# A graph network kernel: adjacency counts from blocks of four destinations, one-hots made eight blocks at a time, and a flat attention loop

### Which function is being tuned?

```python
# L0: mean of edge features per node, then an MLP with layer norm and PReLU
agg = segment_sum(edge_attr, dst) / max(cnt, 1)
h = concat([x, agg]) @ W1 + b1
h = layer_norm(h) * gamma + beta
h = where(h >= 0, h, prelu_a * h) @ W2 + b2
# L1: three steps of symmetric propagation
for _ in range(3):
    x = 0.5 * segment_sum((x * norm_out)[src], dst) * norm_in + 0.5 * h0
x @ W.T
# L2: attention over edges, 8 heads
score = exp(clip(sum(K[src] * Q[dst]) / sqrt(16), -5, 5))
segment_sum(V[src] * score, dst) / (segment_sum(score, dst) + 1e-6)
# L3: edge and neighbour sums, then an MLP
```

### Which lines change?

- Blocks of 4 destinations with up to 128 edges replace blocks of 8 with up to 256, so 32 counts of 196 columns stand in place of 16 pairs of 392.
- The one-hots of 8 blocks are made in one instruction per table. Both tables and the one-hots are laid out with two blocks side by side, so the innermost run has two elements. All one-hots of a window have a buffer of their own.
- An eviction still takes 784 counts, now of four blocks.
- Gamma, beta and the slope of PReLU are applied by ScalarE (two activations for each half) as it takes the transposed hidden row out of PSUM, and VectorE combines the results in one step; the biases are added as three bf16 parts.
- The tables are made in two halves; the second is made by VectorE after the second window.
- L0's two chains of VectorE steps take turns, with a few large instructions between them.
- Attention is written out for all 49 windows, and ScalarE makes the gather indices of window w+2 before the standard deviation and `transposed_onehot`.

```diff
-BN, BT = 8, 2
+BN = 4
-BR = BT * P // ROW
+BR = P // ROW
-RING = 4
+QB = 8
+EV = 4
...
 def attention(eng, body):
-    for w in range(5):
-        body(W(0, w, 0), W(0, w - 1, 0) if w else None, None, 0, 2)
-    with eng.Fori(0, 5) as i:
-        for h in range(8):
-            body(W(i, 5 + h, 8), W(i, 4 + h, 8), W(i, h // 4, 2), h % 4, 2)
-    for h in range(4):
-        w = 45 + h
-        body(W(0, w, 0), W(0, w - 1, 0), W(0, 10, 0), h, min(2, NW - 1 - w))
+    for w in range(NW):
+        c = (w - 5) // CHUNK_W
+        body(W(0, w, 0), W(0, w - 1, 0) if w else None, W(0, c, 0) if w >= 5 else None, (w - 5) % CHUNK_W, min(2, NW - 1 - w))
...
@@ ScalarE
             def l0(w, e, f, summed=True):
                 if f is not None:
                     act.wait_ge(s_tp, f.v * 3 + 3 if e is None else e.v * 3 + 1)
-                    copy(hT[:, :, :], psB[:, 0:2 * P].rearrange("p (a n) -> p a n", n=P)).then_inc(s_tc, 1)
+                    act.wait_ge(s_hT, f.v + 1)
+                    for a in range(2):
+                        h = psB[:, a * P:(a + 1) * P]
+                        nc.scalar.activation(hp[:, a, :], h, ACT.Relu, bias=beta[:, a:a + 1], scale=gamma[:, a:a + 1]).then_inc(s_half, 1)
+                        nc.scalar.activation(hn[:, a, :], h, ACT.Identity, bias=beta_n[:, a:a + 1], scale=gamma_n[:, a:a + 1]).then_inc(s_half, 1)
...
+                    if f is not None and q == 4:
                         std_of(f.v * 2 + 2)
-                    if e is not None and q == 4:
-                        std_of(e.v * 2 + 1)
+                    if e is not None and q == 5:
+                        hidden_std(e.v * 2 + 1)
...
             def l2(w, e, c, j, ahead):
...
+                if ahead == 2:
+                    indices(w.plus(2))
                 if e is not None:
                     std_of(VAR2 + e.v + 1)
                 if ahead:
                     transposed_onehot(w.plus(1))
-                if ahead == 2:
-                    indices(w.plus(2))
...
@@ VectorE
+            def transposed_hidden(f):
+                dve.wait_ge(s_half, f.v * 4 + 4)
+                V.scalar_tensor_tensor(hT[:, :, :], hp[:, :, :], pos[:, :], hn[:, :, :], ALU.mult, ALU.add).then_inc(s_hT, 1)
+
+            def lo_onehots(w, q):
+                at = w.v * WB + q * QB
+                dve.wait_ge(s_blk, w.v * (WB // EV) + (q + 1) * (QB // EV))
+                V.tensor_tensor(loh[:, q * QB // 2:(q + 1) * QB // 2, :, :],
+                                lo_t[:, bass.ds(at, QB)].rearrange("p (b t) -> p b t", t=2).unsqueeze(2).to_broadcast([P, QB // 2, P, 2]),
+                                rep_lo[:, :, :].unsqueeze(1).to_broadcast([P, QB // 2, P, 2]), ALU.is_equal).then_inc(s_coh, 1)
+
+            def comb_onehots(w, q):
...
+            def l0(w, e, f, link, hidden):
...
+                batch(lo_onehots, 0)
+                batch(comb_onehots, 0)
+                if f is not None:
+                    transposed_hidden(f)
+                batch(lo_onehots, 1)
+                batch(comb_onehots, 1)
                 if w is not None:
                     dve.wait_ge(s_edge, w.v + 1)
                     onehot(w, iota_f[:, :]).then_inc(s_oh0, 1)
...
+                step(ends)
+                step(hid)
+                step(ends)
+                step(hid)
+                batch(lo_onehots, 2)
+                step(ends)
+                step(hid)
+                batch(comb_onehots, 2)
+                step(ends)
+                batch(lo_onehots, 3)
+                step(hid)
+                step(ends)
+                step(hid)
+                step(ends)
+                step(ends)
+                batch(comb_onehots, 3)
...
@@ TensorE
                     if w is not None:
-                        if b % 2 == 0:
-                            pe.wait_ge(s_evac, w.v * (WB // 2) + b // 2 + 1)
-                        pe.wait_ge(s_coh, w.v * (WB + 2) + b + 1 + (b // 8 + 1))
-                        for t in range(BT):
-                            m = mm(pair[(b // 2) % 2][:, b % 2, 0:BW], loh[:, b // 8, :, (b % 8) * BT + t], coh[:, b % RING, t, :],
-                                   start=(t == 0), stop=(t == BT - 1))
-                        m.then_inc(s_blk, 1)
+                        if b % EV == 0:
+                            pe.wait_ge(s_evac, w.v * (WB // EV) + b // EV + 1)
+                        if b % QB == 0:
+                            pe.wait_ge(s_coh, w.v * (2 * NQ) + 2 * (b // QB + 1))
+                        at = b % 2 * 256
+                        m = mm(pair[(b // EV) % 2][:, b // 2 % 2, at:at + BW], loh[:, b // 2, :, b % 2], coh[:, b // 2, :, b % 2],
+                               start=True, stop=True)
+                        if b % EV == EV - 1:
+                            m.then_inc(s_blk, 1)
```

More of the change, by code:

```diff
@@ L53 @@
 ROW = 32
-BR = BT * P // ROW
+BR = P // ROW
 ER = -(-E // ROW) + BR
-CW = 7
-NCH = NW // CW
-CB = CW * WB
-RING = 4
+CB = 112
+NCH = NB // CB
+HALF = NCH // 2
+QB = 8
+NQ = WB // QB
+EV = 4
 ZS = 64.0
-FAR = 1024.0
+FAR = 8192.0
 RW = -(-E // CHUNK)
@@ L146, in skewed, with skewed_twice @@
     body(None, W(0, NW - 1, 0))
-def skewed_twice(eng, body):
+def skewed_twice(eng, body, tables, tables_ready=None):
     body(W(0, 0, 0), None, None)
     body(W(0, 1, 0), W(0, 0, 0), None)
-    with eng.Fori(0, (NW - 3) // 2) as i:
+    tables()
+    body(W(0, 2, 0), W(0, 1, 0), W(0, 0, 0))
+    body(W(0, 3, 0), W(0, 2, 0), W(0, 1, 0))
+    if tables_ready is not None:
+        tables_ready()
+    with eng.Fori(0, (NW - 5) // 2) as i:
         for h in range(2):
-            body(W(i, h + 2, 2), W(i, h + 1, 2), W(i, h, 2))
+            body(W(i, h + 4, 2), W(i, h + 3, 2), W(i, h + 2, 2))
     body(W(0, NW - 1, 0), W(0, NW - 2, 0), W(0, NW - 3, 0))
@@ L309, in build @@
         need, at = carve(r_zq, at, (RW + 1,))
[L311 to L314, removed]
+        w1a, w1b, hbuf, hneg = (r_l0[:, D2 * i:D2 * i + D2] for i in range(4))
+        w2a, w2b = (r_l0[:, 4 * D2 + D * i:4 * D2 + D * i + D] for i in range(2))
+        hT = r_l0[:, 5 * D2:6 * D2].rearrange("p (a n) -> p a n", n=P)
+        hn, at = carve(r_l0, 6 * D2, (2, P))
+        hp, at = carve(r_l0, at, (2, P))
+        assert at <= K * P + D
+        bias, at = carve(r_l0, 6 * D2, (D2 + D,), F32, 3)
+        rest, at = carve(r_l0, at, (D2 + D,), F32, 3)
+        assert at <= K * P + D
+        part_a, _ = carve(r_l0, 2 * D2, (D2 + D,), BF16, 3)
+        part_b, _ = carve(r_l0, 3 * D2, (D2 + D,), BF16, 3)
         src_all = sb("src_all", [P, NW, K], I32)
@@ L325, in build @@
         iota_f = sb("iota_f", [P, P])
-        iota_b = sb("iota_b", [P, BW], F16)
+        gamma = sb("gamma", [P, 2])
+        beta = sb("beta", [P, 2])
+        gamma_n = sb("gamma_n", [P, 2])
+        beta_n = sb("beta_n", [P, 2])
+        pos = sb("pos", [P, 1])
+        bias3 = sb("bias3", [3, D2 + D], BF16)
+        ones3 = sb("ones3", [3, P], BF16)
+        stats_h = sb("stats_h", [P, 6])
+        mv_h = sb("mv_h", [P, 2])
+        std_h = sb("std_h", [P, 1])
+        rstd_h = sb("rstd_h", [P, 1])
         ident = sb("ident", [P, P])
@@ L397, in build @@
         s_first = sem("first_edges_ready"); s_offw = sem("offsets_written"); s_offr = sem("block_offsets_loaded")
-        s_rowi = sem("block_rows_ready"); s_pack = sem("block_edges_gathered")
+        s_rowi = sem("block_rows_ready"); s_pack = [sem(f"block_edges_gathered{i}") for i in range(2)]
         s_comb = sem("block_tables_ready"); s_ct = sem("block_tables_transposed"); s_ctc = sem("block_tables_copied")
@@ L698, in _, with copy_tables @@
             copy(tot[:, :], psB[0:NW, 0:WB]).then_inc(s_totc, 1)
[L699 to L704, removed]
             act.wait_ge(s_clip, 1)
             nc.scalar.activation(clip[:, :, :], clip[:, :, :], ACT.Sqrt).then_inc(s_sqrt, 1)
+            def copy_tables(half):
+                for n, (table, a, b) in enumerate(TABLE_COPIES):
+                    act.wait_ge(s_ct, half * 4 + n + 1)
+                    at = (half * HALF + a) * CB
+                    copy((comb_t, lo_t)[table][:, at:at + (b - a) * CB], (psA if n % 2 == 0 else acc[:, 0, :])[:, 0:(b - a) * CB]).then_inc(s_ctc, 1)
+            copy_tables(0)
             act.wait_ge(s_fold, 1)
@@ L743, in l0 @@
                     act.wait_ge(s_abf, w.v + 1)
-                for q in range(WB // 2):
-                    if e is not None and q == 2:
-                        act.wait_ge(s_mm, e.v * 2 + 1)
+                for q in range(WB // EV):
+                    if e is not None and q == 1:
+                        act.wait_ge(s_mm, e.v + 1)
                         copy(hneg, psA[:, D2:2 * D2]).then_inc(s_xw, 1)
@@ L926, in _ @@
             setup(V.scalar_tensor_tensor(over[0:CB, 0:NCH], blk_row[:, :], -float(ROW), blk_end[:, :], ALU.mult, ALU.add))
[L927 removed]
+            setup(V.tensor_scalar(over[0:CB, 0:NCH], over[0:CB, 0:NCH], float(P), None, ALU.is_gt))
```

(172 more changed lines are left out.)

211 lines of the change are left out of this document (68 added, 143 removed).

### What does the profiler show before the change?

How to read it: one execution, slowest core, us unless ns; L and a number is a source line. 1 busy time by engine, 2 the same in 40 slices (tenths; PEclk the granted TensorE clock), 3 DMA queues, 4 the chain that set the end, 5 groups by cost and what they waited for, 6 DMA issues and landing times.

```text
span 3229.2 us, 58849 instructions
## 1 busy us (share of the span) xinstructions
PE 2696.8 (84%) x19240; PEld 2074.3 (64%) x19240; DVE 2169.9 (67%) x5361; ACT 996.3 (31%) x1518; POOL 968.4 (30%) x1006
## 2 busy tenths in 40 slices
PE   7756888888888899999999996577777877778778
PEld 7654666666666688888877774555555555555554
DVE  8768999999999533233344444567676776767775
ACT  0003444544544200000001111444344443444444
POOL 1460000000000000000000003777777676767750
PEclk9999999999999999999999997789999999999998
DMA  3115444444444588888866664466666565656654
GB/s 82 12 20 136 165 166 163 162 173 173 172 160 166 221 300 301 294 300 300 300 248 239 238 243 141 135 185 201 191 194 206 183 196 185 191 183 204 197 172 140
DMA packets 212761, 616.39 MB, mean 191 GB/s; under 512 B 53614, under 2 KB 144962, under 8 KB 181276
## 3 DMA queue, kind: packets, MB, share of 16 engines
q1 hardware_dynamic: 159100, 433.26, 38.9%
q0 software_dynamic: 46480, 123.70, 12.4%
q10 hardware_dynamic: 7056, 57.81, 5.1%
HBM read 526.13 MB, written 89.38 MB: 191 GB/s over the span
## 4 chain that ended last, share of the span: by engine, by line
PE 53%; DVE 18%; ACT 12%; issue 9%; POOL 6%; DVEq 1%; DMA 1%; ACTq 0%; POOLq 0%; SPq 0%
PE acc L1576 21%; PE pair L1610 6%; ACT r_l L775 6%; PE pair L1549 6%; DVE r_rows L1071 4%; PE acc L1534 4%; DVE sc L1150 4%; PE pair L1627 3%; POOL r_st L627 3%; ACT r_l L777 3%; POOL r_rows L655 2%; ACT L720 2%; DVE r_rows L1148 2%; PE psA L1473 1%; PE psA L1599 1%
## 5 line engine op out<-in xcount | busy, mean ns | idle before, releaser
L655 POOL DMA_INDIRECT r_rows<-kv_tab,idx_cur x882 | 835.7, 947 | 310.3 <-issue 265.9
L1576 PE MATMUL acc<-r_zq,r_rows 128*128 128x256 f16 x7203 | 820.3, 273 | 6.4 <-DVE r_zq L987 6.4
L1576 PEld LDWEIGHTS acc<-r_zq,r_rows 128*128 128x128 bf16 x7203 | 710.0, 99 | 105.2 <-issue 10.8
L637 POOL DMA_DIRECT2D kv_tab<-store x49 | 26.5, 542 | 1695.8 <-DVE store L1098 1661.0
L1549 PE MATMUL pair<-r_rows 128*128 128x392 bf16 x1568 | 360.9, 347 | 99.6 <-DVE r_rows L1071 80.2
L1071 DVE TENSOR_SCALAR r_rows<-iota_b,comb_cur 128x392 bf16<-128x392 f16 x1568 | 429.9, 316 | 2.3 <-PE pair L1549 2.2
L1610 PE MATMUL pair<-r_zq,r_l 128*128 (+1 forms) x1764 | 251.9, 301 | 180.7 <-DVE r_rows L1148 108.9
L725 ACT CAST r_zq<-pair 128x784 bf16<-128x784 f32 x392 | 315.1, 815 | 214.2 <-PE pair L1549 213.6
L1610 PEld LDWEIGHTS pair<-r_zq,r_l 128*128 128x128 f32 x1764 | 229.1, 209 | 213.3 <-DVE r_rows L1148 99.2
L1627 PE MATMUL pair<-r_oh,r_w 128*128 128x512 bf16 (+1 forms) x1716 | 365.9, 369 | 0.0
L1549 PEld LDWEIGHTS pair<-r_rows 128*128 128x128 bf16 x1568 | 189.8, 150 | 245.3 <-DVE r_rows L1071 219.2
(11 more groups left out here) (214 smaller groups left out, 3164.1 us busy)
## 6 DMA issues: line engine op xcount, KB each, us to landing
r_rows<-adj SPq DMA_DIRECT2D x147, 1568.0 KB, 6.9
adj<-r_zq SPq DMA_DIRECT2D x49, 1568.0 KB, 5.1
r_oh<-adj SPq DMA_DIRECT2D x132, 512.0 KB
r_rows<-in_edge_attr ACTq DMA_DIRECT2D x49, 1152.0 KB, 5.1
r_tab<-drow_tab SPq DMA_DIRECT2D x49, 576.0 KB, 4.4
r_rows<-kv_tab,idx_cur POOLq DMA_INDIRECT x882, 2.8
r_rows<-adj SPq DMA_DIRECT2D x12, 640.0 KB, 4.5
kv_tab<-store POOLq DMA_DIRECT2D x49, 128.0 KB, 6.1
```

What stands on the lines that cost most here:

```text
L655: pool.indirect_dma_start(rows[:, w.mod(2), k * D2:(k + 1) * D2], None, kv_tab, bass.IndirectOffsetOnAxis(ap=idx_cur[:, w.mod(2), k:k + 1] ...
L1576: m = mm(acc[:, G.mod(2), 0:width], aslot[:, G.mod(3), s, :], z[:, s, :], start=(s == 0), stop=(s == NW - 1))
```

### How fast was the old version?

| | before |
|---|---|
| median of 3 runs | 3230.82 us |
| the profiled execution, its span | 3231.1 us, 3229.2 us |
| PE, DVE, ACT, POOL busy over the span | 84%, 67%, 31%, 30% |
| 500 to 700 us (first stage): PE, DVE, ACT busy | 173.7, 193.5, 99.1 us of 200 |
| 2300 to 2500 us (attention): PE, DVE, ACT, POOL busy | 152.7, 138.7, 85.5, 147.6 us of 200 |
| ACT, copy of 784 counts per partition out of PSUM, first stage | 815 ns, 392 times |
| ACT, the two steps of `transposed_onehot` in attention | 4482 and 2123 ns per window |
| pieces "issue" of the chain at 2307, 2496, 2688, 2879 us | 4.84, 5.21, 4.98, 5.58 us |

### Did it help?

The kernel now needs 3.5% less time.

| | before | after |
|---|---|---|
| median | 3230.62 us (4 runs, 3230.29 to 3232.82) | 3119.32 us (4 runs, 3116.35 to 3119.78) |
| ratio, 95% interval | | 0.9652 [0.9635, 0.9669] |
| span of the profiled execution | 3229.2 us | 3117.4 us |
| first window's first VectorE instruction | 264.0 us | 222.4 us |
| from there to the first propagation matmul | 830.0 us | 795.2 us |

The kernel is 3.5% faster. By the two traces 41.6 us come from the earlier start, 34.8 us from the first stage and 36.6 us from attention; the rest is nearly unchanged (1.7 us longer at the end, 0.5 us shorter in between). The forecast was 3045 us.

A forecast was written before the change was run, and what follows sets the result against it. VectorE was taken to pace the first stage, with two new waits making 14.1 us a window, and GpSimd's gathers to limit attention. First stage 120, setup 32 and attention 33 sum to 185 us saved: predicted 3045 us, range 2965 to 3130.

The forecast's parts named there:

- VectorE set the pace of the first stage before: First stage, counting with L0: VectorE sets its pace, 49 windows at 16.6 us, no idle time ahead of its one-hots.
- The new work of a window: First stage, VectorE: batched one-hots and tables save 4 us, scale and slope steps 0.9 us, leaving 11.6 us of work.
- The feared halving of the rate by runs of two elements: First-stage one-hots at half rate: 6.4 us more a window, about 20 us each, kernel some 3300 us; slower given 0.06.
- Two new waits of 1.6 and 0.9 us: First stage: VectorE waits for ScalarE's scaled copies (1.6 us) and the hidden row's root (0.9 us); window 14.1 us.
- TensorE counts half as many columns and does not bind: First stage: TensorE, with half as many columns to count, was said not to limit the window; no time given.
- Scale and slope behind the transposes: First stage, VectorE: gamma, beta, two slope steps and column copy go, one 0.42 us combining step comes; 0.9 us less.
- Setup worth 32 us: Before the first window: half the tables let windows start near 222 us, not 264; second half costs 8 us inside.
- Attention worth 33 us: Attention: GpSimd's gathers wait 43 us for indices, the most there is to win; 33 us of it taken.
- the turns of the loop: Attention: the loop's turns were said to stop the chain for 5 us each.
- late indices: Attention: gather indices stand behind 6.6 us of ScalarE work, so GpSimd's gathers wait for them.

### Why was the prediction right in direction and too large in size?

The main cause of the measured outcome. The kernel went from 3230.6 to 3119.3 us, a ratio of 0.9652; the forecast was 3045 us, and the time lies in its range, near the slow end. Of the 111 us, the flat attention gives 41: with attention put back into its loop alone the kernel took 3160.0 us. Making the tables in halves gives 14: with both halves made at once it took 3133.2 us. The other 57 us or so are the wider table instructions and the first stage (counting into the adjacency, with L0), and there the change freed far more than it won: VectorE's work in a window fell from 16.1 to 11.5 us, the window only from 16.7 to 15.6 us. A ring through TensorE and ScalarE set the new pace. It is closed by the square root of the hidden row's variance, which ScalarE takes behind one eviction (its copy of 784 counts out of PSUM) too many. Moving that root ahead of one eviction, alone, took the kernel to 3026.6 us (one run) and the window to 13.6 us.

Point by point:

- VectorE set the pace of the first stage before: right. It was busy 193.5 us of 200.
- The new work of a window, forecast at 11.6 us: right, in part by luck. It took 5.0 us off a pace of 16.6 us, of which VectorE was busy 16.1; measured were 4.6 us less. Its terms are loosely added: 16.6 less 4 and 0.9 is 11.7, and its batches at the old rate are 2.4 and 3.7 us, not 2.6 and 3.8. Measured are 11.5 us, with batches of 1568 elements in 0.96 us and of 1024 in 0.68. The feared halving of the rate by runs of two elements did not come.
- Two new waits of 1.6 and 0.9 us, so a window of 14.1 us: this is the step that failed, in its size. The places were right, but the waits measured 2.3 and 1.6 us, the window 15.6 us. Over 48 windows the 1.5 us make 72 us, and 3045 missed 3119 by 74; the other misses nearly cancel (the setup gave 12 us less, the end of the stage, from its last window to the first propagation matmul, was 8 us shorter, attention gave 4 us more). The estimate looked at what lies right in front of each wait. The wait for the root is instead what is left of a ring of 15.5 us that contains only 2.4 us of VectorE, so work saved outside those 2.4 us can only lengthen it. The wait at the combining step (of the scaled halves of the transposed hidden row) was slack: moving that step 1.5 us later, alone, left the kernel at 3123.6 us (one run). Only with the root moved too did it count, 28 us more (2998.4 us).
- "TensorE counts half as many columns and does not bind": wrong. It was busy 11.1 of 15.5 us and stands in the ring, and its clock is part of the price. In the kernel before, its granted clock was 0.99 in this stage; in the changed one it paused 3.1 us a window and was granted 0.87. Windows took 14.90 us at a granted clock of 1.00, 15.4 to 15.6 at 0.89 and 16.3 at 0.79, with 11.5 to 11.6 us of VectorE in each. The Trainium skill, "TensorE: Matmul & The Clock Gate", part 1, says that the gate halves the engine's clock when it has been too little busy; by that rule a pause on TensorE can be paid twice, and the traces agree: with the root moved the pause was 1.6 us and the clock 1.00 throughout the stage.
- Scale and slope behind the transposes, forecast at 0.9 us a window as VectorE work: it is worth more, and for another reason. With them alone put back on VectorE the kernel took 3187.7 us, 68 us more, and a window 17.1 us, with 4.7 us of idle VectorE. The steps made VectorE's part of the ring 0.8 us longer, TensorE paused 3.95 us, and its granted clock was 0.80.
- Setup worth 32 us: too large. The start came 42 us earlier, at 222 us as forecast. But the first windows took 22 us more than before up to the third, not only the 8 us of the second half: VectorE idled 13.9 us in the second window, waiting for the hidden product behind the first edge load. The net is 20 us. With both halves made at once that wait was still there (14.6 us), and the first windows took 13 us more than before.
- Attention worth 33 us: right, 36.6 us by the traces (first to last gather). The forecast named two causes, the turns of the loop and late indices. It is the loop; the early indices alone win nothing: with the loop back and the early indices kept, that stretch took 1141.9 us, as before (1142.4). Whether the flat version needs them too, no run shows. The Trainium skill, "Runtime: NRT & Kernel Launch", section on instruction fetch mechanics, says that a taken branch outside the instructions at hand stalls the engine until they are fetched; by that rule each turn stops the engines once, and the trace agrees, with stops of 5.0 to 5.6 us at each turn.

What stays open: how the 57 us divide. The parts do not add: scale and slope put back alone cost 68 us, more than the 57 us of which they are a part, because they stand in the ring. The wider table instructions are seen only in the start, which with both halves made at once was still 17 us earlier than before. The blocks of four with their batches no run undid alone.

### What carries over to other kernels?

When the busiest engine is relieved, do not take its new work plus the nearest waits as the new pace: follow the chain of waits once around a whole window, through every engine with a fixed order, and add it up. A small step that another engine does late can set the pace: here one square root of 0.3 us, behind one eviction, cost 1.9 us a window, where the busiest engine had 11.5 us of work. Look then at pauses on TensorE, which cost clock as well here, and at loops with large bodies, whose turns stopped the chain for 5 us each.

### What was not expected of the hardware?

TensorE's granted clock was lower where its one long pause in a window was longer: 0.87 over the first stage of the changed kernel with a pause of 3.1 us, 1.00 with the root moved and a pause of 1.6 us, 0.80 with scale and slope back on VectorE and a pause of 3.95 us. The mean busy share hides this: 73% in the changed kernel, 72% with the root moved, because a lower clock makes the same work take longer (at full clock a window of the changed kernel has 9.78 us of it in 14.90, 66%). The row of the pause with the root moved:

```profile
500.47 0.88 PE L1622 MATMUL pair<-r_rows 128*128 128x196 bf16 x8 [1.64 <-DVE r_rows L1104]
```

The fall does not follow every such pause. Rows of TensorE in two windows of the changed kernel, the counts behind the pause and the 14 passes of edge features after them:

```profile
284.80 0.86 PE L1622 MATMUL pair<-r_rows 128*128 128x196 bf16 x8 [3.07 <-DVE r_rows L1104]
...
285.83 1.73 PE L1604 MATMUL acc<-r_oh,r_rows 128*128 128x128 f32 x14
...
299.70 0.86 PE L1622 MATMUL pair<-r_rows 128*128 128x196 bf16 x8 [3.07 <-DVE r_rows L1104]
...
300.83 3.20 PE L1604 MATMUL acc<-r_oh,r_rows 128*128 128x128 f32 x14
```

After a pause of 3.07 us the first window ran on at full speed (1.73 us for the 14 passes). In the next, after an equal pause, the eight counts still ran at full speed, and the passes took 3.20 us, at the lower of the two levels, 1.2 GHz. Once lowered, the clock came back within the same window, so that the clock of single windows is 0.79, 0.89 or 1.00. What decides between the three, no run here shows.
